# First expert bias: from a TensorE product to a VectorE addition

## The edit

`b1` is no longer split into two parts and multiplied by a matrix of ones. One fp32 copy of its transpose goes to device memory and comes back to all 128 partitions in one broadcast DMA of 1 MB (`b1_all`), issued ahead of the 2 MB of `b2_all`. In the loop, `up` has 12 products; DVE adds the bias from PSUM into `hid` (`h_bias`), ahead of `x_low(i + 2)`; GELU then works on `hid` in place. `up(i)` waits for the addition of tile i - 2 where it waited for its GELU. On POOL two fills go. Hunks that only change the counts of two semaphores are left out.

```diff
--- before.py
+++ after.py
@@ -218,7 +218,7 @@
 
         in_a, end_a = region(start)
         w1_h, w1_l = in_a("w1_h", [P, E, DC, DE], F32R), in_a("w1_l", [P, E, DC, DE], F32R)
-        b1_hl, ones_r = in_a("b1_hl", [P, E, DE], F32R), in_a("ones_r", [P, P], F32R)
+        b1_all = in_a("b1_all", [P, E, DE])
         b1_s, lane = in_a("b1_s", [P, 2 * E]), in_a("lane", [P, 1])
         iota, token, upper_half = in_a("iota", [P, P]), in_a("token", [P, TT]), in_a("upper_half", [P, TT])
         token16 = in_a("token16", [P, TT], F16)
@@ -241,7 +241,7 @@
         assert end_b[0] <= zone_c
 
         in_q, end_q = region(q_own_at)
-        b1_th, b1_tl = in_q("b1_th", [2 * E, P], F32R), in_q("b1_tl", [2 * E, P], F32R)
+        b1_t = in_q("b1_t", [2 * E, P])
         assert end_q[0] <= q_own_at + 2 * NQ * 4
         in_t, end_t = region(after_w2)
         zero, gate4 = in_t("zero", [YO, WIDE]), in_t("gate4", [P, TT, 2, 4])
@@ -316,7 +316,8 @@
 
         eb_in, b2_in = sem("eb_in"), sem("b2_in")
         made, zeroed, masks = sem("made"), sem("zeroed"), sem("masks")
-        b1_hi, b1_both = sem("b1_hi"), sem("b1_both")
+        b1_sent, b1_in = sem("b1_sent"), sem("b1_in")
+        biased = sem("biased")
         gate_out, need_done, safe = sem("gate_out"), sem("need_done"), sem("safe")
         ew_in = [sem(f"ew_in{n}") for n in range(W_PIECES)]
         ew_hi, ew_lo = sem("ew_hi"), sem("ew_lo")
@@ -336,6 +337,9 @@
         xnv = rows[0:2 * DUMP, 0:D].rearrange("(b t p i) d -> b i p t d", t=QT, p=QP, i=2)
         x1v = out.rearrange("(b t p) d -> b p t d", t=QT, p=QP)
         ctxv = ctxT.rearrange("b (c p) n -> b c p n", p=P)
+
+        b1_rows = gates_dram.rearrange("a b c -> (a b c)")[0:E * DE].rearrange("(r c) -> r c", c=P)
+        b1_line = gates_dram.rearrange("a b c -> (a b c)")[0:E * DE].rearrange("(a n) -> a n", a=1)
 
         raw_k = pr[:].rearrange("p a b c n -> p (a b c n)")[:, 0:CC * D]
         raw_q = pr[:].rearrange("p a b c n -> p (a b c n)")[:, CC * D:CC * D + DC * D]
@@ -530,11 +534,8 @@
                         sp.wait_ge(s_full, 12 * (GROUPS - 1))
                         load_pieces(E, E + 2)
                     if g == GROUPS:
-                        sp.wait_ge(zeroed, 1)
-                        sp.wait_ge(b1_hi, 1)
-                        sp.dma_start(b1_hl[0:1, :, :].bitcast(F32), b1_th[:, :].bitcast(F32)).then_inc(b1_both, 16)
                         wait_free(sp, "b1", 0)
-                        sp.dma_start(b1_hl[1:2, :, :].bitcast(F32), b1_tl[:, :].bitcast(F32)).then_inc(b1_both, 16)
+                        sp.dma_start(b1_rows, b1_t[:, :]).then_inc(b1_sent, 16)
                         sp.wait_ge(s_full, 12 * GROUPS)
                         load_pieces(E + 2, 2 * E)
 
@@ -582,6 +583,9 @@
                     after(g)
 
                 wait_full(sp, "O1", B - 1)
+                sp.wait_ge(b1_sent, 16)
+                sp.dma_start(b1_all[:, :, :].rearrange("p e f -> p (e f)"),
+                             b1_line.broadcast_to([P, E * DE])).then_inc(b1_in, 16)
                 sp.dma_start(b2_all[:, :, :], b2.rearrange("(a e) n -> a e n", a=1).broadcast_to([P, E, D])
                              ).then_inc(b2_in, 16)
                 sp.wait_ge(route, 15)
@@ -718,8 +722,6 @@
                               allow_small_or_imprecise_dtypes=True).then_inc(made, 1)
                     pool.iota(token[:, :], [[QP, TT]], base=-HALF_TOKENS, channel_multiplier=1,
                               allow_small_or_imprecise_dtypes=True).then_inc(made, 1)
-                    pool.memset(ones_r[:, :].bitcast(F32), 1.0).then_inc(made, 1)
-                    pool.memset(b1_hl[:, :, :].bitcast(F32), 0.0).then_inc(zeroed, 1)
 
                 def after(g):
                     if g == GROUPS - 3:
@@ -988,13 +990,12 @@
                     if g == GROUPS - 1:
                         wait_full(act, "b1", 0)
                         act.wait_ge(x_full, XU * GROUPS)
-                        act.activation(b1_th[:, :], bank_of("b1", 0)[0:2 * E, 0:P], ACT.Copy).then_inc(b1_hi, 1)
+                        act.activation(b1_t[:, :], bank_of("b1", 0)[0:2 * E, 0:P], ACT.Copy).then_inc(freed("b1", 0), 1)
                     if g == GROUPS:
                         act.wait_ge(kst_in[1], 48 * GH * (GROUPS // 2))
                         act.wait_ge(qst_in[1], 48 * (GROUPS // 2))
                         act.wait_ge(pv_done, 3 * GROUPS)
                         wait_full(act, "den", GROUPS - 1)
-                        act.wait_ge(b1_both, 32)
                         for n in range(ACT_EARLY):
                             w_part(n)
 
@@ -1122,10 +1123,8 @@
                                    ACT.Copy).then_inc(xh_done, 1)
 
                 def gelu(i):
-                    act.wait_ge(h_full, i + 1)
-                    if i >= 2:
-                        act.wait_ge(ht_full, i - 1)
-                    act.activation(hid[:, i % 2, :], HP[:, i % 2, 0:DE], ACT.Gelu).then_inc(gelu_done, 1)
+                    act.wait_ge(biased, i + 1)
+                    act.activation(hid[:, i % 2, :], hid[:, i % 2, :], ACT.Gelu).then_inc(gelu_done, 1)
 
                 def h_high(i):
                     act.wait_ge(ht_full, i + 1)
@@ -1356,15 +1355,11 @@
                     dve.tensor_tensor(out=lo, in0=lo.bitcast(F32), in1=hi, op=ALU.subtract).then_inc(ew_lo, 1)
 
                 def after(g):
-                    if g == GROUPS - 1:
-                        dve.wait_ge(b1_hi, 1)
-                        dve.tensor_tensor(out=b1_tl[:, :], in0=bank_of("b1", 0)[0:2 * E, 0:P], in1=b1_th[:, :],
-                                          op=ALU.subtract).then_inc(freed("b1", 0), 1)
                     if g == GROUPS:
                         for n in range(4):
                             w_part(n)
                     if g == GROUPS + 2:
-                        dve.wait_ge(made, 8)
+                        dve.wait_ge(made, 7)
                         dve.tensor_scalar(behind[:, :], iota[:, :], float(DUMP + 1), lane[:, 0:1], ALU.add,
                                           ALU.is_le).then_inc(masks, 1)
 
@@ -1611,6 +1606,13 @@
                 def expert_of(i):
                     return dve.value_load(which_i[0:1, i:i + 1], min_val=0, max_val=E - 1)
 
+                def h_bias(i, e):
+                    dve.wait_ge(h_full, i + 1)
+                    if i >= 2:
+                        dve.wait_ge(ht_full, i - 1)
+                    dve.tensor_tensor(out=hid[:, i % 2, :], in0=HP[:, i % 2, 0:DE], in1=b1_all[:, e, :],
+                                      op=ALU.add).then_inc(biased, 1)
+
                 def y_bias(i, e):
                     dve.wait_ge(y_full, i + 1)
                     if i >= 2:
@@ -1622,15 +1624,20 @@
                 x_low(0)
                 e = expert_of(0)
                 x_low(1)
+                dve.wait_ge(b1_in, 16)
+                h_bias(0, e)
                 h_low(0)
                 dve.wait_ge(b2_in, 16)
                 for i in range(TILES):
+                    if i + 1 < TILES:
+                        after = expert_of(i + 1)
+                        h_bias(i + 1, after)
                     if i + 2 < TILES:
                         x_low(i + 2)
                     y_bias(i, e)
                     if i + 1 < TILES:
-                        e = expert_of(i + 1)
                         h_low(i + 1)
+                        e = after
 
 
             @block.tensor
@@ -2029,11 +2036,10 @@
                 def up(i, e):
                     pe.wait_ge(xl_done, i + 1)
                     if i >= 2:
-                        pe.wait_ge(gelu_done, i - 1)
+                        pe.wait_ge(biased, i - 1)
                     h = HP[:, i % 2, 0:DE]
-                    pe.matmul(h, ones_r[:, :], b1_hl[:, e, :], start=True, stop=False)
                     for c in range(DC):
-                        pe.matmul(h, xTs[:, 0, i % 2, c, :], w1_h[:, e, c, :], start=False, stop=False)
+                        pe.matmul(h, xTs[:, 0, i % 2, c, :], w1_h[:, e, c, :], start=c == 0, stop=False)
                         pe.matmul(h, xTs[:, 0, i % 2, c, :], w1_l[:, e, c, :], start=False, stop=False)
                         last = pe.matmul(h, xTs[:, 1, i % 2, c, :], w1_h[:, e, c, :], start=False, stop=c == DC - 1)
                     last.then_inc(h_full, 1)
@@ -2062,7 +2068,6 @@
 
                 pe.wait_ge(which_done, 1)
                 pe.wait_ge(table_done, 1)
-                pe.wait_ge(b1_both, 32)
                 pe.wait_ge(rest_out, PE_LOW)
                 fold_x(0)
                 fold_x(1)
```

More of the change, by code:

```diff
@@ L737, in after @@
                     pool.memset(going[:, :, :], 1.0).then_inc(made, 1)
-                    pool.wait_ge(made, 7)
+                    pool.wait_ge(made, 6)
                     pool.memset(going[:, :, 0:1], 0.0).then_inc(made, 1)
@@ L744, in after @@
                     pool.tensor_scalar(upper_half[:, :], token[:, :], 0.0, None, ALU.is_ge).then_inc(made, 1)
```

(10 more changed lines are left out.)

## What the kernel has to compute

```python
# x: (16, 224, 512); w1: (8, 512, 256); b1: (8, 256); w2: (8, 256, 512); b2: (8, 512)
x = x + _L0_xattn_ref(_layernorm(x, axis=-1), ctx_768, ...)
...
h = jax.nn.gelu(jnp.einsum('bsd,edh->bseh', x, w1) + b1, approximate=False)
expert_out = jnp.einsum('bseh,ehd->bsed', h, w2) + b2
out = jnp.einsum('bse,bsed->bsd', gates, expert_out)
```

## The kernel as it stood

| what | us |
|---|---|
| time, median of 3 (lowest, highest) | 1487.53 (1486.69, 1489.5) |
| the profiled execution: its time; its span | 1488.93; 1487.1 |
| PE, DVE, ACT, POOL busy in the span | 1394.2, 988.8, 841.5, 1080.7 |
| first gather of the expert loop starts; last product of `down` starts | 1235.96; 1479.15 |
| `up`'s bias product, L2034: mean of one in the loop | 0.368 |
| other products of `up`, L2036 to L2038: mean of one | 0.284 |
| products of `down`, L2055 to L2057: mean of one | 0.395 |
| a tile's period, from one `fold_h` to the next (1361.54, 1365.15) | 3.61 |
| hand-over from PE to DVE, end of `down` (1365.31) to `y_raw` (1365.46) | 0.15 |
| hand-over from DVE to ACT, end of `y_raw` (1362.53) to `y_out` (1362.57) | 0.04 |
| the weight parts on ACT waited for `b1_both` before 1187.11 | 0.34 |

### Its profile

The page is one execution under the profiler, slowest core; times in us unless marked ns, Lnnn a source line. Parts: engine busy times, 40 slices in busy tenths (PEclk is TensorE's granted clock), DMA queues, the critical chain, the costliest instruction groups (busy, mean ns, idle before and its releaser), DMA issues.

```text
span 1487.1 us, 34308 instructions
## 1 busy us (share of the span) xinstructions
PE 1394.2 (94%) x11524; PEld 1109.3 (75%) x11524; DVE 988.8 (66%) x1425; ACT 841.5 (57%) x1823; POOL 1080.7 (73%) x917
## 2 busy tenths in 40 slices
PE   3899999999999999999999999999999677999997
PEld 3677777777777777777777777777777346888896
DVE  5557777776767767676777777777676586444443
ACT  4355665665655665656656566565654453555554
POOL 4277878878787878787878787887876814666665
PEclk9989999999999999999999999999999787999999
DMA  5444555554555545555455555545454673777785
GB/s 195 104 124 103 144 147 146 142 157 123 156 135 146 147 132 153 140 143 139 135 140 139 143 144 138 161 127 162 103 140 125 216 159 80 141 139 130 142 138 83
DMA packets 134952, 206.74 MB, mean 139 GB/s; under 512 B 33808, under 2 KB 70832, under 8 KB 134656
## 3 DMA queue, kind: packets, MB, share of 16 engines
q1 hardware_dynamic: 120544, 173.20, 43.0%
q0 software_dynamic: 14240, 31.35, 11.8%
HBM read 64.29 MB, written 38.66 MB: 69 GB/s over the span
## 4 chain that ended last, share of the span: by engine, by line
PE 85%; DVE 9%; issue 2%; DMA 1%; SPq 1%; ACT 1%; POOL 1%; POOLq 0%; DVEq 0%; ACTq 0%
PE M L384 14%; PE M L385 13%; PE M L386 13%; PE S L1785 11%; PE O L1801 9%; PE M L1762 5%; PE M L2038 2%; PE M L2036 2%; PE M L2037 2%; PE M L2055 2%; PE M L2057 2%; PE M L2056 2%; DVE mx_parts L1220 2%; PE S L2026 2%; PE M L1819 2%
## 5 line engine op out<-in xcount | busy, mean ns | idle before, releaser
L622 POOL TENSOR_TENSOR psum_p<-psum_p,pr 125x896 f32<-125x896 f32 x254 | 543.0, 2138 | 109.8 <-ACT pr L906 84.4
L906 ACT ACTIVATE pr<-S 125x448 f32<-125x448 f32 x768 | 387.0, 542 | 203.0 <-PE S L1785 197.3
L1216 DVE TENSOR_REDUCE mx_parts<-M 112x2 f32<-112x1024 f32 x256 | 305.7, 1216 | 84.7 <-PE M L1762 84.6
L1785 PE MATMUL S<-qst,kst 128*125 128x224 f32 x1536 | 267.3, 288 | 5.7 <-ACT pr L906 3.0
L1785 PEld LDWEIGHTS S<-qst,kst 128*125 128x125 f32 x1536 | 222.5, 189 | 54.2 <-issue 21.7
L1801 PE MATMUL O<-pr,v 125*32 125x224 f32 x3072 | 184.1, 362 | 0.1
L1220 DVE TENSOR_REDUCE mx_parts<-M 112x4 f32<-112x952 f32 x128 | 141.0, 1143 | 60.2 <-PE M L1762 60.0
L619 POOL TENSOR_TENSOR psum_p<-pr 125x896 f32<-125x896 f32 x64 | 135.3, 2114 | 50.6 <-ACT pr L906 50.4
L384 PE MATMUL M<-ctx_h,wk_h 128*128 128x376 f32 (+1 forms) x384 | 137.5, 358 | 11.5 <-DVE lgs L1330 7.5
L874 ACT ACTIVATE kh_s<-M,bk_s 128x376 fp32r<-128x376 f32 (+1 forms) x128 | 73.2, 572 | 113.3 <-PE M L386 110.5
L385 PE MATMUL M<-ctx_l,wk_h 128*128 128x376 f32 (+1 forms) x384 | 130.1, 339 | 0.0
(11 more groups left out here) (258 smaller groups left out, 2991.2 us busy)
## 6 DMA issues: line engine op xcount, KB each, us to landing
kst<-kh_s SPq DMA_DIRECT2D x512, 93.8 KB, 2.2
kst<-kl_s SPq DMA_DIRECT2D x256, 93.8 KB, 2.2
ctx_r<-ctxT SPq DMA_DIRECT2D x48, 375.0 KB, 3.9
qst<-qh_s SPq DMA_DIRECT2D x128, 112.0 KB, 3.0
rows_d<-x_res SPq DMA_DIRECT2D x32, 448.0 KB, 4.9
w_l<-w SPq DMA_DIRECT2D x16, 512.0 KB, 7.6
x_ln<-x SPq DMA_DIRECT2D x17, 448.0 KB, 4.7
q_own<-qh_s SPq DMA_DIRECT2D x256, 28.0 KB, 1.8
```

The costliest lines, as they stand in the source:

```text
L622: pool.tensor_tensor(out=total, in0=total, in1=tiles[half], op=ALU.add).then_inc(sum_step, 1)
L906: act.activation(pr[0:KP, (3 * g + p) % 2, j, :, :], S[0:KP, n % SB, 0:2 * NQ].rearrange("p (i n) -> p i n", i=2), ACT.Exp).then_inc(exp_d ...
L1216: dve.tensor_reduce(mx_parts[0:QP, pair, u, 0:1], M[0:QP, pair, 0:FIRST_KEYS], AX.X, ALU.max).then_inc(max_done, 1)
L1785: last = pe.matmul(S[0:KP, n % SB, NQ * h:NQ * (h + 1)], kst[:, i, j, o:o + KP], qst[:, i, j, :], start=True, stop=True)
```

## Measured

Run time went up by 0.66%.

The kernel after takes 1498.45 us (median of 4, 1497.47 to 1499.03) against 1487.56 us before (1486.69 to 1489.5): the ratio is 1.0066 with a 95% interval of 1.0044 to 1.0089. It is slower by 0.7%, where 1480.0 us was forecast.

The account below looks back on a forecast made before the run. TensorE (PE) was taken to limit the expert loop. One product less in 63 tiles at 0.12 us, 7.6 us, off 1487.5 us gave 1480.0 us, 8 times in 10 between 1475.5 and 1484.5 us.

Parts of the forecast that it names:

- PE is the limit and a product costs 0.12 us a tile: Expert loop: PE busy 49.67 of 50 us, so removing one product in 63 tiles saves 0.12 us each, 7.6 us.
- the new first product inherits its 0.20 us: Start of `up`: part of the bias product's 0.20 us is the change from transposes and stays; counting all would give 12.6.
- The link's length: Between `up` and GELU's end: 0.11 more for hand-over to DVE, 0.43 addition, 0.04, GELU's 0.39; 0.97 us.
- It fits, with some 0.2 us left: Before `fold_h`: the 0.97 us link fits the 1.20 us from GELU's old start to the transposes needing it, behind `down`.
- The way to the other side: Longer hand-overs make `fold_h` wait each tile; 0.2 us over the margin loses 5 us, 1492.5 us; slower by over 0.2%: 0.06.
- `x_low` behind the addition, and the broadcast: On DVE `x_low` moves to about 1364.5, ends by 1365.2, ahead of `up` at 1365.72; the 1 MB broadcast lands before the loop.

## Afterwards

### Why the prediction was wrong

**Main cause.** The kernel is 10.9 us slower because the added link through DVE made GELU end later relative to `down`, and PE's sequencer, which reads the next tile's expert number only after GELU's end, no longer had its work done when the array came free. A tile looked at closely took 3.75 us in place of 3.61, which over 62 tiles is 8.7 us; the whole loop took 239.6 us in place of 230.0, 9.6 more, and the part up to its first `fold_h` 1.1 less. What is left of the 10.9 us is no more than executions of one kernel differ by (before: 1486.69 to 1489.5). With nothing but that read moved ahead of the wait for GELU, the kernel took 1480.08 us on a chip where the kernel before took 1489.34: a ratio of 0.9932, where the kernel after had 1.0066.

**PE is the limit and a product costs 0.12 us a tile: right.** The prediction took one product of 0.12 us out of 63 tiles, 7.6 us. Where the gap was closed, with the read moved, the period was 3.49 us, 3.61 less 0.12. The whole loop was 6.5 us shorter than before (223.5 and 230.0), and the kernel 9.3 us faster than before on the same chip (interval of the ratio 0.9915 to 0.9948); what the rest of the 9.3 us is isn't shown. That its 1480.08 us meet the forecast 1480.0 is in part luck, as the kernel before took 1489.34 us there and not 1487.5. The guess that the new first product inherits its 0.20 us holds too: after, the second product started 0.22 us behind the first (1367.03, 1367.25). With a thirteenth product laid beside the addition the period rose from 3.75 to 3.90 us.

**The link's length: right.** It put the addition, two hand-overs and GELU at 0.97 us from where GELU had started. Measured from the start of `up`'s last product, GELU ended 0.71 us later before and 1.30 us later after; the prediction's terms give 0.32 + 0.97 = 1.29.

**"It fits, with some 0.2 us left": the step that failed.** The prediction said that the longer link ends in time because GELU's result isn't needed before the transposes of `fold_h`. It compared GELU's end with the start of these transposes on the array, and there it was true: `fold_h` kept its 0.24 us behind `down`'s last product. But GELU's end has a second reader, the sequencer. Behind that wait it has to issue six transposes, read the expert's number (0.3 us), check it and work out an address. The next weight load can go 1.04 us after GELU's end (1365.98 to 1367.02), and the array now is free for it 0.76 us after GELU's end. In the kernel before the sequencer reached that point some 0.3 us ahead of the array (GELU's end at 1364.34 and 1.04 make 1365.38, the weight load went at 1365.70), which no row of busy time shows. Even so, that weight load waited 11 times in the kernel before, 5.0 us in all; that kernel with only its read moved was not run, so what it would gain isn't shown. GELU's end moved by 0.60 us relative to `fold_h` (from 0.81 ahead of it to 0.21), so 0.32 us of lead became a wait of 0.28, the 0.27 us of the gap. The loop then was a ring: 1.40 us from the first to the last product of `up`, 0.42 to the start of the addition, 0.88 to GELU's end, 1.05 to the first product of the next `up`, 3.75 us in all, longer than the array's own 3.49. When the addition was left out, still with 12 products, the time was 1481.72 us where the kernel before took 1489.34, so the missing product isn't what opened the gap. When the kernel before was given a second read and nothing else it rose from 1489.34 to 1510.15 us.

**The way to the other side was looked for in the wrong place.** The prediction's rival was a wait of `fold_h` for the longer link, at 1492.5 us. The link was indeed the cause, but in the whole expert part the weight loads of `fold_h` waited 3.7 us for GELU, where they had waited 2.0 before, and those of the first product of `up` waited 20.1 us, where they had waited 5.0.

**`x_low` behind the addition, and the broadcast: harmless, as said.** DVE's low part of x (`x_low`) ended at 1366.12, `up` could have started at about 1366.76 and did at 1367.03; moving the read closed the gap with `x_low` still behind the addition. The first addition ran at 1244.31 and had waited for PE's product, not for the broadcast, which was issued at 1202.5. The part ahead of the loop was even 1.6 us shorter.

The page "Perfetto Trace Analysis" of the Trainium skill, section "Tensor Engine Instruction (MATMUL, LD_WEIGHTS)", has a matmul wait for its semaphores in a queue behind the sequencer, with the sequencer free for the next instruction. By that rule the read would not be held up by GELU, and the kernel after would have run at about the 1480 us that it took with the read moved. Here the measurement differs, and it decides: in all 62 tiles of both traces the read started 0.05 to 0.35 us after GELU's end, for instance at 1364.5 (GELU's end 1364.34) before and at 1366.2 (1365.98) after. `fold_h` waits for two semaphores, but the second, `hl_done`, was passed by an instruction of the sequencer itself, in that tile of the kernel before at 1363.6, ahead of GELU's end. The sequencer's next instruction, a wait of `fold_x` for a result that was there since 1360.81, came at 1364.4, and in each of 61 tiles, before and after, it came 0.05 us behind GELU's end. So the sequencer was held by the wait for GELU. Whether it would also be held where only matmuls and weight loads follow such a wait isn't shown.

### What to carry to other kernels

An engine's sequencer has its own path. Before a wait is made longer or later, look at what stands behind it in that engine's program: in this kernel register reads and address arithmetic behind the wait started only when it ended, and cost nothing only as long as the array had work queued for that time. Put such reads ahead of the wait. When a slack is computed, compute it for every instruction behind the wait, up to the next one whose address depends on a register, and not for the waiting instruction alone.

### What the runs showed of the hardware

- One read of a register from SBUF with its check on PE takes 0.65 us of the sequencer's time (0.30 the read, 0.15 and 0.02 the arithmetic and the assertion, the rest between them). In the kernel before it was hidden in most tiles (the weight load behind it waited 11 times, 5.0 us in all), and it cost 20 us when it was doubled.
- A busy share can hide the pace. PE was busy 49.67 us of 50 before, 49.10 after, and 48.11 in the kernel before with two reads, while one tile took 3.61, 3.75 and 3.93 us. The number of matmuls in the stretch told more: 342, 316 and 313, at 25, 24 and 25 a tile, are 13.7, 13.2 and 12.5 tiles.
